# Causal attention: first halves first, key and query parts loaded by halves, zero rows waited for slot by slot

## The chip, the cores and the metric

One Trainium2 chip, all 8 cores, each of which runs the same program on its own data. The time is that of the slowest core, in device microseconds (us). A core has TensorE (PE, matmuls), VectorE (DVE), ScalarE (ACT), GpSimd (POOL), SyncE (SP, which issues the transfers here) and 16 DMA engines.

## The reference, cut to what matters

The program is eight layers on an input of 4 x 1024 x 128. The change touches one of them, causal attention with 16 heads of 8 dimensions, here on sequences of 1024:

```
Q, K, V = (heads(WQ), heads(WK), heads(WV))
score = jnp.einsum('bhqd,bhkd->bhqk', Q, K) / jnp.sqrt(jnp.asarray(D_K, x.dtype))
score = score + mask                                   # causal
score = score - jnp.max(score, axis=-1, keepdims=True)
score = jnp.exp(score)
score = score / jnp.sum(score, axis=-1, keepdims=True)
out = jnp.einsum('bhqk,bhkd->bhqd', score, V)
return out.transpose(0, 2, 1, 3).reshape(B, S, E) @ WO
```

## The kernel before

`causal_attention` takes the 16 heads in four groups of four. A group r and a half of its 1024 queries make a *chunk* (r, half); the list `CHUNKS` gives their order. Queries and keys are split into three bf16 parts each (`first`, `second`, `third`: ScalarE, ScalarE, GpSimd, with VectorE's differences between them), and the nine products of parts are one matmul: `QK` has 72 rows for each group (3 query parts x 3 key parts x 8 dimensions), in one of four slots. Rows of the slot that hold no parts are filled with zeros and ones from the constant `c_pads` (56 rows, four transfers of 896 KB), and the mask for the diagonal, 32 KB, follows them on the same queue.

Group 0 gets its 72 rows through TensorE: a *pick* is three matmuls with a selecting matrix into PSUM, copied by ScalarE or VectorE (L1531, L1659, L1703); there are 8 for the first half of the columns and 8 for the second. Groups 1 to 3 go through HBM: `keep(g)` writes the parts out (L1458, L1459), `load_round(r)` reads them back in six transfers (three of Q, L1400, three of K, L1403). Q parts stand in a group of eight rows each, so a Q transfer has 24 source rows; a K transfer writes the same 8 rows three times, and its source is `of_part.unsqueeze(0).broadcast_to([PARTS, HD, GROUP])`: three copies outermost.

For each chunk:

1. *Scores.* TensorE writes 128 queries x up to 512 keys into one of three PSUM banks (L1556, on the diagonal L1559 adds the mask); VectorE takes the row maximum (L1731). A chunk of the first half has 11 of these, one of the second half 27; 152 in all.
2. *Turn.* The maxima of the chunk are put together (L1736), transposed by TensorE (L1564) and split by VectorE into three bf16 parts in five operations (L1738, L1712, L1718, L1720, L1716).
3. *Maxima rows.* SyncE writes the three parts, 4 KB each, into rows of Q's slot (`maxima(g)`, L1453), so that the next matmul subtracts the maximum.
4. *Second products.* TensorE forms the transposed scores with it (`second`, L1594), in another ring of three banks, after a wait for the maxima rows of its chunk; ScalarE takes the exponentials (L1676), 152 in all, 11 or 27 for a chunk; GpSimd clears the upper triangle (L1499).
5. *Values.* TensorE multiplies by V with a column of ones (L1610); GpSimd lays a group's V out in `VS`. ScalarE copies the sums out (L1667). In a *normal* TensorE transposes them (L1578) and VectorE divides (L1743, L1746).

The last steps are the output projection and the sum with X (L1749, L1752). `CausalOrder.lay` plans the work ahead from estimated costs and writes one list, `order.pe`, that TensorE runs through strictly in order: scores, turns and normals as one ring of three banks, second products and values between them. ScalarE, VectorE and GpSimd follow in the same order. SyncE has an order written out by hand: `keep(1)`, `keep(2)`, `load_round(1)`, `keep(3)`, `maxima(0)`, `load_round(2)`, `maxima(1)`, `load_round(3)`, then the other maxima.

## Time and profile before

| what | us |
| --- | --- |
| median of 3 runs | 940.28 (939.91 to 963.3) |
| the profiled execution, its own time | 938.91 |
| its span, slowest core (core 4) | 937.2 (cores 925.0 to 937.2) |
| busy over the span: PE / DVE / ACT / POOL | 710.6 / 602.3 / 429.1 / 417.2 |
| L1731, 152 row maxima on DVE: busy | 91.0 |
| L1676, 152 exponentials on ACT: busy | 76.3 |
| first score on PE, last value written by the stage | 243.5, 395.1 |

Rows below are of core 4. A row of a timeline has its start and duration in us, the line of the kernel, what is written and read, and how many instructions are merged (x9). The bracket is the idle time of the engine ahead of it and what ended that. Durations of merged instructions overlap a little. A row of a DMA view gives the bytes in a stretch, and the queue's packet time as a share of 16 engines.

### The profile page before, as it was taken

Reading aid. Unit: us, or ns where it says so; the run is one execution under the profiler, and the core shown is the slowest. Engines: PE = TensorE matmul, PEld = TensorE weight load, DVE = VectorE, ACT = ScalarE, POOL = GpSimd, SP = SyncE. Lnnn points to the kernel's source line nnn. Section 1 sums busy time; section 2 is a strip of 40 time slices with the busy share of each in tenths; the row PEclk is TensorE's granted clock in tenths of the full one; section 3 lists DMA queues with packets and bytes.
Section 4 is the critical chain, followed back from the end, with each engine's and each line's share of the span. In section 5 each row is a group of like instructions: output and inputs, shape, how many; then the busy total and the mean of one; then the engine's idle time right before and its main releaser. Section 6 shows DMA issues by size and latency. Waiting matters only on the chain. (4 is left out here: it accounts for less than half of the span.)

```text
span 937.2 us, 14556 instructions; the slowest of 8 cores (925.0 to 937.2 us)
## 1 busy us (share of the span) xinstructions
PE 710.6 (76%) x5084; PEld 406.8 (43%) x5084; DVE 602.3 (64%) x1227; ACT 429.1 (46%) x854; POOL 417.2 (45%) x358
## 2 busy tenths in 40 slices
PE   3388687777679999869887898766566666888776
PEld 1011355454333343336665577542223333575465
DVE  4499534634499894277746585448899957747523
ACT  4544123323236667447643575436433414644542
POOL 3297202203011231379803785121699729814821
PEclk9689989987899999999989899989598898999888
DMA  5872000005611000011100011001466311100110
GB/s 151 259 199 67 11 1 23 12 1 125 153 53 53 2 2 2 25 41 37 36 13 13 12 36 37 1 17 48 159 202 211 102 54 23 36 13 12 24 24 12
DMA packets 19246, 53.85 MB, mean 57 GB/s; under 512 B 4223, under 2 KB 7231, under 8 KB 18223
## 3 DMA queue, kind: packets, MB, share of 16 engines
q1 hardware_dynamic: 19175, 52.94, 19.9%
q8 instruction: 41, 0.67, 0.3%
q14 instruction: 30, 0.25, 0.1%
HBM read 44.00 MB, written 1.64 MB: 49 GB/s over the span
## 5 line engine op out<-in xcount | busy, mean ns | idle before, releaser
L1731 DVE TENSOR_REDUCE causal_peak_parts<-psum 128x1 f32<-128x512 f32 (+3 forms) x152 | 91.0, 653 | 18.8 <-PE psum L1559 15.0
L1676 ACT ACTIVATE arena<-psum 128x512 f32<-128x512 f32 (+1 forms) x152 | 76.3, 583 | 40.2 <-PE psum L1594 40.0
L2497 POOL TENSOR_TENSOR arena<-arena,w_minus_half 128x16 f32<-128x16 f32 x27 | 78.6, 2910 | 34.2 <-DVE arena L2350 34.2
L1499 POOL TENSOR_SCALAR_AFFINE_SELECT arena<-arena 128x128 f32<-128x128 f32 (+2 forms) x88 | 30.2, 345 | 121.0 <-ACT arena L1676 117.5
L987 POOL TENSOR_TENSOR arena<-arena 128x1024 f32<-128x1024 f32 (+1 forms) x32 | 73.9, 2335 | 20.4 <-POOLq L680 13.8
L2240 ACT ACTIVATE arena<-psum,arena 128x128 f32<-128x128 f32 x208 | 56.6, 383 | 56.4 <-DVE arena L2366 56.4
L1986 PE MATMUL psum<-weights_layers,arena 128*128 128x512 f32 x108 | 59.1, 674 | 17.4 <-DVE arena L2339 10.1
L1556 PE MATMUL psum<-arena 128*128 128x512 bf16 (+3 forms) x192 | 57.9, 347 | 10.6 <-DMA causal_mask<-in_c_causal 6.2
L982 ACT ACTIVATE psum<-arena,weights_later 128x1024 f32<-128x1024 f32 x32 | 35.7, 1118 | 54.2 <-DVE arena L1016 52.3
L2492 POOL TENSOR_TENSOR arena<-arena 128x1024 f32<-128x1024 f32 x23 | 54.1, 2354 | 7.6 <-DVE arena L2339 7.6
L3255 PE MATMUL psum<-w_identb 128*128 128x512 bf16 x162 | 44.6, 429 | 12.5 <-PEq L581 3.8
L2506 POOL TENSOR_TENSOR arena<-arena 128x1024 f32<-128x1024 f32 x27 | 51.3, 1901 | 3.8 <-POOL arena L2500 3.5
L2358 DVE COPY arena<-psum 128x512 f32<-128x512 f32 x26 | 18.0, 691 | 53.9 <-PE psum L2003 53.7
L1594 PE MATMUL psum<-arena 128*128 128x512 bf16 (+3 forms) x192 | 50.0, 333 | 2.6 <-ACT arena L1676 2.4
L1016 DVE TENSOR_TENSOR_SCAN arena<-psum,arena 128x644 f32<-128x644 f32 x32 | 49.7, 1553 | 0.0
L216 POOL TENSOR_TENSOR ln_rstd<-ln_var,w_minus_half 128x4 f32<-128x4 f32 x16 | 16.3, 1016 | 72.6 <-DVE ln_var L141 72.6
L953 PE MATMUL psum<-arena,m_sel 96*128 96x132 bf16 x64 | 17.4, 362 | 40.7 <-DVE arena L1024 29.8
L971 PE MATMUL psum<-arena,weights_first 128*128 128x512 f32 (+1 forms) x128 | 47.4, 499 | 0.8 <-DVE arena L1024 0.8
L2735 POOL TENSOR_SCALAR arena<-arena 128x2 f32<-128x2 f32 (+2 forms) x11 | 2.1, 192 | 103.1 <-DVE arena L2695 103.1
L2215 ACT ACTIVATE arena<-psum 128x1024 f32<-128x1024 f32 x27 | 28.3, 1049 | 38.6 <-PE psum L1986 38.6
L317 POOL TENSOR_TENSOR arena<-arena 128x1024 f32<-128x1024 f32 (+1 forms) x17 | 37.6, 2220 | 14.8 <-DMA arena<-scan_rows_small 14.8
L347 DVE TENSOR_TENSOR_SCAN arena<-psum,arena 128x1024 f32<-128x1024 f32 x16 | 36.5, 2284 | 7.7 <-POOL arena L317 7.6
(367 smaller groups left out, 1744.0 us busy)
## 6 DMA issues: line engine op xcount, KB each, us to landing
arena<-scan_rows_large SPq DMA_DIRECT2D x32, 512.0 KB, 4.4
arena<-scan_rows_small SPq DMA_DIRECT2D x32, 256.0 KB, 4.3
arena<-arena SPq DMA_DIRECT2D x54, 130.0 KB, 2.4
arena<-in_c_pads SPq DMA_DIRECT2D x4, 896.0 KB
weights_layers<-in_pack_layers SPq DMA_DIRECT2D x1, 3378.0 KB, 20.8
weights_later<-in_pack_later SPq DMA_DIRECT2D x1, 2094.5 KB, 12.3
arena<-causal_parts_q SPq DMA_DIRECT2D x9, 192.0 KB
arena<-causal_parts_k SPq DMA_DIRECT2D x9, 192.0 KB
```

The lines of the kernel that those rows point to most:

```text
L971: mm = pe.matmul(bank[6 + c][:, span], k.ident, weight[:, i % 2, c * BANK:(c + 1) * BANK][:, span], start=False, stop=i % J == J - 1, skip ...
L987: pool.tensor_tensor(inputs[i % 4][:, span], lane(k, i % LANES)[:, span], DU[:, i // J, span], ALU.mult).then_inc(input_up.sem, 1)
L1016: dve.tensor_tensor_scan(state[:, i % 2, PRE:], decay(i)[:, PRE:], inputs[i % 4][:, PRE:], carry[:, i % 2:i % 2 + 1], ALU.mult, ALU.add).t ...
L1556: mm = pe.matmul(o, QK[:, r, 0, q_columns(hh, qt * P, P)], QK[:, r, 1, col + part_of * BANK:col + part_of * BANK + size], start=True, stop ...
L1594: mm = pe.matmul(o, QK[:, r, 1, col + kt * P:col + (kt + 1) * P], QK[:, r, 0, q_columns(hh, lo, size)], start=True, stop=True)
L1676: act.activation(probs_of(t)[:, heads[0]:heads[0] + len(heads), lo - half * BANK:hi - half * BANK], place, ACT.Exp, scale=SCALE).then_inc( ...
L1731: dve.tensor_reduce(part[:, heads[0]:heads[0] + len(heads), qt, part_of:part_of + 1].rearrange("p h a -> p (h a)"), place[:, 0:len(heads) ...
L1986: mm = pe.matmul(bank[pair_of(i) + m], columns(i), w["wqkv"][:, m * INNER:(m + 1) * INNER], start=True, stop=True)
L2240: e = act.activation(PR[:, s, h, :], two(3)[:, h * P:(h + 1) * P], ACT.Exp, bias=LOW[:, s, h:h + 1])
L2492: pool.tensor_tensor(COS[s4], COS[s4], SIN[s4], ALU.add).then_inc(ready2.sem, 1)
L2497: pool.tensor_tensor(RN[:, s4, :], SS[:, s4, :], k.minus_half[:, 0:2 * HEADS], ALU.pow).then_inc(rn_in.sem, 1)
L2506: pool.tensor_tensor(heads, heads, RN[:, s4, :].unsqueeze(2).broadcast_to([P, 2 * HEADS, HD]), ALU.mult).then_inc(rot.sem, 1)
```

## The change

`CHUNKS` begins with the first halves of groups 0, 1 and 2, then come the second halves 0, 1, 2, 3 and the first half of 3. Key parts lie by halves like the query parts (`columns`), and a half of a group is written out in one transfer (`keep(g, half)`) and loaded in four (`load_half`: one of Q, three of K). Only the first half of group 0 is picked through TensorE; its second half is loaded. The zero rows stay 56 for each slot, and score matmuls keep 128 rows (`USED = P`), but each slot's zero rows have a semaphore of their own and are waited for with the slot. The maxima go to rows 72 to 74. Each of the three parts of a turn is sent on as soon as it is there, and the split takes four operations. `VS` has two buffers. ScalarE waits for the kept halves at its third tile. The planner has other costs.

```
-    CHUNKS = [(0, 0), (0, 1), (1, 0), (1, 1), (2, 0), (2, 1), (3, 1), (3, 0)]
+    CHUNKS = [(0, 0), (1, 0), (2, 0), (0, 1), (1, 1), (2, 1), (3, 1), (3, 0)]
...
-                act = max(act, pe + 0.25, value_end[tile - 4] + 0.2 if tile >= 4 else 0.0) + 0.2 + cols * 0.00084
-                act_end.append(act)
+                act = max(act, pe + 0.25, value_end[tile - 4] + 0.2 if tile >= 4 else 0.0) + 0.05 + cols * 0.00084
+                act_end.append(act + 0.12)
...
-                    cost = 0.15 + cols * 0.00104 if step[0] == "score" else 1.5
+                    cost = 0.08 + cols * 0.00104 if step[0] == "score" else 1.5
...
-    PEAK = 96
+    PEAK = ROWS
+    USED = P
...
-            sp.dma_start(QK[ROWS:P, s, :, :], k.dram["c_pads"]).then_inc(cleared.sem, 16)
+            sp.dma_start(QK[ROWS:USED, s, :, :], k.dram["c_pads"]).then_inc(padded[s].sem, 16)
...
-        def load_round(sp, r):
+        def load_half(sp, r, half):
 
-            sp.wait_ge(written[r].sem, written[r].at(48))
+            sp.wait_ge(written[r][half].sem, written[r][half].at(16))
+            cols = columns(0, half * BANK)
+            of_q = kept[r, half, 0].rearrange("c (e h) t -> (c e) (h t)", e=HD)
+            sp.dma_start(QK[0:ROWS, r, 0, cols], of_q.unsqueeze(0).broadcast_to([PARTS, PARTS * HD, IN * BANK])).then_inc(loaded[r][half].sem, 16)
             for a in range(PARTS):
-                rows = slice(a * PARTS * HD, (a + 1) * PARTS * HD)
-                sp.dma_start(QK[rows, r, 0, :].rearrange("p (n x) -> p n x", n=HALVES),
-                             kept_q[r].rearrange("n c (e h) t -> (c e) n (h t)", e=HD)).then_inc(loaded[r].sem, 16)
-                of_part = kept_k[r, a].rearrange("(e h) t -> e (h t)", e=HD)
-                sp.dma_start(QK[rows, r, 1, :], of_part.unsqueeze(0).broadcast_to([PARTS, HD, GROUP])).then_inc(loaded[r].sem, 16)
+                of_part = kept[r, half, 1, a].rearrange("(e h) t -> e (h t)", e=HD)
+                sp.dma_start(QK[a * PARTS * HD:(a + 1) * PARTS * HD, r, 1, cols],
+                             of_part.unsqueeze(0).broadcast_to([PARTS, HD, IN * BANK])).then_inc(loaded[r][half].sem, 16)
...
-                keep(1)
-                keep(2)
-                load_round(sp, 1)
-                keep(3)
+                for half in range(HALVES):
+                    for count in (first, second, third):
+                        sp.wait_ge(count.sem, count.at(2 * half + 2))
+                    if half == 0:
+                        for g in range(1, GROUPS):
+                            keep(g, 0)
+                        load_half(sp, 1, 0)
+                load_half(sp, 2, 0)
+                for g in range(GROUPS):
+                    keep(g, 1)
                 maxima(0)
-                load_round(sp, 2)
+                load_half(sp, 0, 1)
                 maxima(1)
-                load_round(sp, 3)
-                for g in range(2, len(CHUNKS)):
+                load_half(sp, 3, 0)
+                load_half(sp, 1, 1)
+                maxima(2)
+                load_half(sp, 2, 1)
+                load_half(sp, 3, 1)
+                for g in range(3, len(CHUNKS)):
                     maxima(g)
...
-                        if r and i == order.last_score[c - 1] + 1 and CHUNKS[c - 1][0] < r:
-                            pe.wait_ge(loaded[r].sem, loaded[r].at(16 * 2 * PARTS))
+                        if c and i == order.last_score[c - 1] + 1:
+                            for half in range(CHUNKS[c][1] + 1):
+                                if (r, half) not in arrived:
+                                    arrived.append((r, half))
+                                    pe.wait_ge(loaded[r][half].sem, loaded[r][half].at(LOADS))
+                                    pe.wait_ge(padded[r].sem, padded[r].at(16))
...
-                    dve.wait_ge(s1_free.sem, s1_free.at(n + 1))
-                    dve.tensor_copy(lowb[:, 0, :], low[:, 0, :]).then_inc(split.sem, 1)
...
+                    maxima = place[0:IN * PER_HALF, 0:P]
+                    dve.tensor_scalar(lowb[:, 0, :], maxima, -1.0, None, ALU.mult).then_inc(split.sem, 1)
+                    dve.wait_ge(split.sem, split.at(PARTS * g + 1))
+                    dve.scalar_tensor_tensor(out=low[:, :], in0=maxima, scalar=-1.0, in1=lowb[:, 0, :], op0=ALU.mult, op1=ALU.subtract).then_inc(s1_free.sem, 1)
```

What SyncE issues at the start of the stage, before: the picks' matrices, the pads (four), the mask (the rows between are the layer norm's), then the kept writes of groups 1 and 2 and the first transfers of round 1.

```order
L1360 DMA causal_pick<-in_c_pick 128x1728
L1362 DMA arena<-in_c_pads 56x8192 x4
L161 ISA x29
L163 ISA x7
L101 UNCONDITIONAL_BRANCH
L1439 UNCONDITIONAL_BRANCH
L1443 DMA causal_mask<-in_c_causal 128x128
L1458 DMA causal_parts_q<-arena 32x3x512 x2
L1459 DMA causal_parts_k<-arena 32x3x1024
L1458 DMA causal_parts_q<-arena 32x3x512 x2
L1459 DMA causal_parts_k<-arena 32x3x1024
L1400 DMA arena<-causal_parts_q 24x2x2048
L1403 DMA arena<-causal_parts_k 24x1x4096
```

And after:

```order
L1362 DMA causal_pick<-in_c_pick 128x1728
L1364 DMA arena<-in_c_pads 56x8192 x4
L161 ISA x29
L163 ISA x7
L101 UNCONDITIONAL_BRANCH
L1440 UNCONDITIONAL_BRANCH
L1444 DMA causal_mask<-in_c_causal 128x128
L1455 DMA causal_parts_kept<-arena 32x6x512 x3
L1402 DMA arena<-causal_parts_kept 72x1x2048
L1405 DMA arena<-causal_parts_kept 24x1x2048 x3
L1402 DMA arena<-causal_parts_kept 72x1x2048
L1405 DMA arena<-causal_parts_kept 24x1x2048 x3
```

The mask stays behind the four pads; the kept writes are now three halves in three transfers, and a load is one Q transfer into 72 rows and three K transfers into 24.

What SyncE issues further on, before, from the kept write of group 3: `low_parts` are the maxima rows, first of chunk 0, then of chunk 1, and the six loads between them are round 2.

```order
L1458 DMA causal_parts_q<-arena 32x3x512 x2
L1459 DMA causal_parts_k<-arena 32x3x1024
L1453 DMA arena<-causal_low_parts 1x16x128 x3
L1400 DMA arena<-causal_parts_q 24x2x2048
L1403 DMA arena<-causal_parts_k 24x1x4096
L1400 DMA arena<-causal_parts_q 24x2x2048
L1403 DMA arena<-causal_parts_k 24x1x4096
L1400 DMA arena<-causal_parts_q 24x2x2048
L1403 DMA arena<-causal_parts_k 24x1x4096
L1453 DMA arena<-causal_low_parts 1x16x128 x3
```

And after, from load (2,0): then the kept second halves, maxima 0, load (0,1), maxima 1, loads (3,0) and (1,1), maxima 2.

```order
L1402 DMA arena<-causal_parts_kept 72x1x2048
L1405 DMA arena<-causal_parts_kept 24x1x2048 x3
L1455 DMA causal_parts_kept<-arena 32x6x512 x4
L1451 DMA arena<-causal_low_parts 1x16x128 x3
L1402 DMA arena<-causal_parts_kept 72x1x2048
L1405 DMA arena<-causal_parts_kept 24x1x2048 x3
L1451 DMA arena<-causal_low_parts 1x16x128 x3
L1402 DMA arena<-causal_parts_kept 72x1x2048
L1405 DMA arena<-causal_parts_kept 24x1x2048 x3
L1402 DMA arena<-causal_parts_kept 72x1x2048
L1405 DMA arena<-causal_parts_kept 24x1x2048 x3
L1451 DMA arena<-causal_low_parts 1x16x128 x3
```

Before, a whole round (two halves) stands between the maxima of chunks 0 and 1, issued after the first and ahead of the second, and round 3 in the same way ahead of chunk 2's; now one half load stands between the first two and two half loads ahead of the third.

In `order.pe` the first second product of chunk 0 stands after 22 scores (before: 21), that of chunk 1 after 33 (before: 48) and that of chunk 2 after 43 (before: 78); after the last score 54 second products follow (before: 48). The place of chunk 2's first one on TensorE in the change, where L1571 are scores, L1574 the mask added to the four heads' diagonal blocks, L1608 second products and L1624 values:

```order
L1571 MATMUL psum<-arena 128x512
L1608 MATMUL psum<-arena 128x256 x2
L1624 MATMUL psum<-arena 32x384 x4
L1571 MATMUL psum<-arena 128x512 x2
L1608 MATMUL psum<-arena 128x256 x2
L1571 MATMUL psum<-arena 128x512
L1608 MATMUL psum<-arena 128x128 x4
L1571 MATMUL psum<-arena 128x256
L1574 MATMUL psum<-causal_mask,w_identb 128x128
L1571 MATMUL psum<-arena 128x256
L1574 MATMUL psum<-causal_mask,w_identb 128x128
L1608 MATMUL psum<-arena 128x512
```

The 128x128 row at L1608 is chunk 1's last, and the 128x512 row after it is chunk 2's first: 43 scores stand ahead of it, ten of them chunk 3's, and all others behind it. In the list before, chunk 2's first stands 35 scores further on.

## Rows read from the trace of the kernel before

**Rows 1.** By stretch: stretch, its length, PE, PEld, DVE, ACT, POOL busy (instructions), PEclk, DMA.
```profile
275.00:282.00 7.00, 4.78 (x27) 1.99 (x27) 6.66 (x18) 0.00 (x0) 0.00 (x0) 0.85 0.07 13
...
340.00:361.00 21.00, 20.89 (x159) 8.38 (x156) 18.21 (x37) 12.62 (x25) 2.91 (x8) 1.00 0.01 1
361.00:387.00 26.00, 24.33 (x178) 8.02 (x177) 3.33 (x12) 22.43 (x48) 9.67 (x29) 1.00 0.01 2
```

**Rows 2.** Waits of PE, 243 to 400: total, times, longest, us.
```profile
PE psum L1556 <- DMA causal_mask<-in_c_causal: 6.2, 1, 6.2
```

**Rows 3.** Timeline of SyncE's queue: start, us, what it issues.
```profile
217.88 2.82 SPq L1362 DMA_DIRECT2D arena<-in_c_pads  x4
224.88 0.36 SPq L1443 DMA_DIRECT2D causal_mask<-in_c_causal  x1
...
244.19 0.30 SPq L1400 DMA_DIRECT2D arena<-causal_parts_q  x1
...
280.27 0.54 SPq L1400 DMA_DIRECT2D arena<-causal_parts_q  x1
...
283.48 0.69 SPq L1403 DMA_DIRECT2D arena<-causal_parts_k  x1
286.67 78.92 SPq L1453 DMA_DIRECT2D arena<-causal_low_parts  x18
```

**Rows 4.** Instructions on tile causal_low_parts, the maxima's rows.
```profile
DMA to landing us min/median/max: 1.6/1.7/6.8
```

**Rows 5.** DMA view, 291.1 to 292.7, then 242 to 243.
```profile
DMA packets 15, 0.12 MB, mean 77 GB/s; under 512 B 0, under 2 KB 0, under 8 KB 0
...
q1 hardware_dynamic: 15, 0.12, 18.2%
...
DMA packets 288, 0.31 MB, mean 312 GB/s; under 512 B 60, under 2 KB 216, under 8 KB 288
```

**Rows 6.** VectorE by line, 224 to 400: busy us, mean ns, idle before.
```profile
L1731 DVE TENSOR_REDUCE causal_peak_parts<-psum 128x1 f32<-128x512 f32 (+3 forms) x152 | 91.0, 653 | 18.8 <-PE psum L1559 15.0 <-PE psum L1556 2.6
...
L1746 DVE TENSOR_TENSOR arena<-psum,causal_inverses 128x128 f32<-128x128 f32 x8 | 2.3, 292 | 0.3
...
L1743 DVE RECIPROCAL causal_inverses<-psum 128x16 f32<-128x16 f32 x8 | 2.0, 247 | 21.8 <-PE psum L1578 21.8
...
L1712 DVE CAST causal_low_parts<-causal_low 16x128 bf16<-16x128 f32 x8 | 1.8, 220 | 0.8
```

**Rows 7.** Timeline of VectorE: start, us, instruction, number, idle before it.
```profile
244.64 1.91 DVE L1731 TENSOR_REDUCE causal_peak_parts<-psum 128x4 f32<-128x512 f32 x3 [6.63 <-PE psum L1559]
...
254.72 0.69 DVE L1731 TENSOR_REDUCE causal_peak_parts<-psum 128x1 f32<-128x512 f32 x1 [0.23 <-PE psum L1559]
...
256.93 0.27 DVE L1738 TENSOR_SCALAR causal_low<-psum 16x128 f32<-16x128 f32 x1
...
258.26 4.85 DVE L1731 TENSOR_REDUCE causal_peak_parts<-psum 128x1 f32<-128x512 f32 x8
...
274.95 0.17 DVE L1736 TENSOR_TENSOR causal_top<-causal_peak_parts 128x16 f32<-128x16 f32 x1
...
278.31 5.13 DVE L1731 TENSOR_REDUCE causal_peak_parts<-psum 128x2 f32<-128x512 f32 x9
...
360.47 0.69 DVE L1731 TENSOR_REDUCE causal_peak_parts<-psum 128x1 f32<-128x512 f32 x1 [0.34 <-PE psum L1559]
...
394.41 0.69 DVE L1752 TENSOR_TENSOR X<-X,psum 128x512 f32<-128x512 f32 x1 [1.25 <-PE psum L1582]
```

**Rows 8.** Timeline of TensorE, its first score.
```profile
243.52 0.27 PE L1556 MATMUL psum<-arena 128*128 128x128 bf16 x1 [6.24 <-DMA causal_mask<-in_c_causal]
```

**Rows 9.** Timeline of ScalarE in the tail, and of GpSimd.
```profile
363.90 3.61 ACT L1676 ACTIVATE arena<-psum 128x512 f32<-128x512 f32 x7 [0.60 <-PE psum L1594]
...
225.47 0.95 POOL L1478 MEMSET Z<- 128x1024 f32 x1
...
228.78 1.16 POOL L1485 TENSOR_TENSOR arena<-arena 128x512 bf16<-128x512 f32 x1 [2.09 <-ACT arena L1648]
```

More of the change, by code:

```diff
@@ L1354, in causal_attention @@
     cleared, picks_loaded = k.count("causal_cleared"), k.count("causal_picks_loaded")
+    padded = [k.count(f"causal_padded{s}") for s in range(SLOTS)]
     pick_mem = ExitStack()
@@ L1443, in _ @@
                 sp.dma_start(mask[:, :], k.dram["c_causal"]).then_inc(cleared.sem, 16)
-                for count in (first, second, third):
-                    sp.wait_ge(count.sem, count.at(len(CH)))
                 def maxima(g):
                     r, half = CHUNKS[g]
-                    sp.wait_ge(split.sem, split.at(4 * g + 4))
                     for a in range(PARTS):
-                        into = QK[PEAK + a:PEAK + a + 1, r, 0, q_columns(0, half * BANK)].rearrange("a (p c) -> a p c", p=IN * PER_HALF)
+                        sp.wait_ge(split.sem, split.at(PARTS * g + a + 1))
@@ L1453, in maxima, with keep @@
+                        into = QK[PEAK + a:PEAK + a + 1, r, 0, columns(0, half * BANK)].rearrange("a (p c) -> a p c", p=IN * PER_HALF)
                         sp.dma_start(into, lowb[:, a, :]).then_inc(peaks_in.sem, 16)
-                def keep(g):
+                def keep(g, half):
                     rows = slice(g * IN * HD, (g + 1) * IN * HD)
-                    for half in range(HALVES):
-                        sp.dma_start(kept_q[g, half].rearrange("a q t -> q a t"), parts[rows, 0, :, half * BANK:(half + 1) * BANK]).then_inc(written[g].sem, 16)
-                    sp.dma_start(kept_k[g].rearrange("a q t -> q a t"), parts[rows, 1]).then_inc(written[g].sem, 16)
@@ L1461, in _ @@
-                keep(1)
-                keep(2)
-                load_round(sp, 1)
-                keep(3)
+                    sp.dma_start(kept[g, half].rearrange("m a q t -> q (m a) t"),
+                                 parts[rows, :, :, half * BANK:(half + 1) * BANK].rearrange("q m a t -> q (m a) t")).then_inc(written[g][half].sem, 16)
+                for half in range(HALVES):
[5 more added lines that the diff above has]
+                        load_half(sp, 1, 0)
@@ L1499, in cap_probs @@
                     pool.affine_select(place, place, [[0, len(heads)], [1, P]], ALU.is_ge, 0.0, base=0, channel_multiplier=-1).then_inc(capped.sem, 1)
+                pool.wait_ge(ready.sem, ready.at(4))
+                for vs in VS:
+                    pool.memset(vs[:, :, :, HD:HD + 1], 1.0).then_inc(ready.sem, 1)
                 values(0)
-                ends = {max(t for t, (c, _) in enumerate(TILES_OF) if CHUNKS[c][0] == r): r for r in range(GROUPS - 1)}
+                values(1)
+                ends = {t: c for c, t in enumerate(order.last_tile[0:-2])}
                 for kind, at in order.pe:
@@ L1614, in _ @@
                 pe.wait_ge(picks_loaded.sem, picks_loaded.at(16))
-                for n in range(len(PICKS) // 2):
+                for n in range(len(PICKS)):
                     pick(n)
                 pe.wait_ge(left.sem, left.at(len(CH)))
-                pe.wait_ge(ready.sem, ready.at(4))
+                pe.wait_ge(ready.sem, ready.at(6))
                 pe.wait_ge(cleared.sem, cleared.at(16 * CLEARED))
-                wait_picked(pe, len(PICKS) // 2)
-                picks = list(range(len(PICKS) // 2, len(PICKS)))
+                pe.wait_ge(padded[0].sem, padded[0].at(16))
+                wait_picked(pe, len(PICKS))
                 last_but_one = order.pe.index(("ring", N - 2))
@@ L1628, in _ @@
                     elif kind == "ring":
-                        if picks and at > 2:
-                            pick(picks.pop(0))
-                        if full[at] == ("score", order.last_score[0] + 1):
-                            while picks:
-                                pick(picks.pop(0))
-                            wait_picked(pe, len(PICKS))
                         ring_step(at)
@@ L3185, in more_constants_attention @@
     pads = np.zeros((P - 72, 2, 4 * SEQ), dtype=np.float32)
-    pads[24:27, 1] = 1.0
+    pads[0:3, 1] = 1.0
     c["c_pads"] = bf16(pads)
```

86 lines of the change are left out of this document (39 added, 47 removed).

## The prediction

> **What bounds the kernel now.** The change touches one stage, the causal attention, 224.6 to 395.1 us of a 937.2 us span. I read it by stretches first [rows 1]: the reader is to see that from 243.5 us VectorE is busy over most of the time until 361, and that ScalarE takes over after it (22.4 of 26 us from 361 to 387). So the stage is a chain of three: until 243.5 a wait, then 152 row maxima on VectorE, then a tail of exponentials on ScalarE. Until 361.2 what delays the next maximum delays the end; what runs on ScalarE there does not, unless TensorE, which works through one list of scores, "second" products (the transposed scores that ScalarE exponentiates) and value products, stands still in front of one.
>
> The waits come next [rows 2]. TensorE waits 6.2 us, put down to the mask, and VectorE's 6.6 us ahead of its first maximum are the same wait [rows 7]. SyncE's queue tells why [rows 3]: the mask, 32 KB, is issued at 224.88 behind four transfers of 896 KB of zero rows. A small transfer that meets an empty queue lands in 1.7 us; the longest of its kind needed 6.8 [rows 4], with round 3's loads, issued from 280.27 to 284.2, ahead of it in the queue [rows 3]. So a transfer waits for what was issued before it on the DMA engines that both use.
>
> Last, which DMA engines those are. At 291.1 to 292.7 only K loads of round 3 are left, and they move 77 GB/s at 18.2% of 16 engines [rows 5]: three engines. Their source has the three copies outermost. The kept writes of 32 rows run at 312 GB/s [rows 5], four times that, so they are spread over far more engines, and the 6.8 us above say that the maxima's 16 pieces, too, partly stand on the three: each of them waits for its share there.
>
> **The change part by part.** I follow the stage with these durations: a maximum 0.60 us (91.0 us over 152 [rows 6]); a turn 1.33 us now (256.93 to 258.26 [rows 7]), and 1.1 after, since one 0.22 us cast of five operations goes [rows 6]; a "normal" 0.54 us (the reciprocal 0.25, the product 0.29 [rows 6]).
>
> *Start: nothing gained.* Waiting for zero rows slot by slot frees the first score from slots 1 to 3, but the mask still stands behind all four pad transfers (the order above shows it), so VectorE starts at 244.64 as before [rows 7].
>
> *Second-half picks gone.* 24 matmuls and 8 ScalarE copies leave chunk 0. Before, its 11 maxima ran from 244.64 to 255.4 [rows 7]; back to back they take 11 x 0.60 = 6.6, so they end at 251.2: 4.2 us early.
>
> *Chunk 1 is now (1,0) and needs its load.* Its kept write stands first behind the mask and is 192 KB where round 1's was 384; SyncE got round 1's at 244.2 [rows 3]. 0.19 MB at 312 GB/s are 0.6 us, so 243.6. A half load is one Q transfer of 288 KB and three K of 96 KB, 589,824 bytes. All of it has a source with the three copies outermost. On three engines it takes 589,824 B / 77 GB/s = 7.7 us. With 1.7 us until something lands: 253.0. From TensorE's first score (243.52 [rows 8]) to VectorE's first maximum (244.64 [rows 7]) are 1.1 us, so VectorE goes on at 254.1, idle 2.9 us.
>
> The Q transfer is the open price: the trace has no Q load in this form. Its nearest rows are the K loads (same broadcast, three engines) and the old Q loads (24 rows outermost, no copies). I take the K loads' price, since the source is the same in form; the other end is rival B. The Trainium skill speaks against this form: "DMA: Bandwidth & Descriptors", section "Rules for kernel authors", says that an outermost dimension of c below 16, such as a leading broadcast of c copies, keeps the whole transfer on at most c engines. The K loads' 18.2% agrees. By that rule the sum is mine; without it, that of rival B.
>
> *Chunk 1, and maxima behind loads.* Its 11 maxima and a turn: 254.1 + 6.6 + 1.1 = 261.8. The parts of chunk 0's maxima are split near 256.5, but on the three engines their rows stand behind load (2,0) (253.0 + 7.7 = 260.7) and four kept writes (4 x 0.6 = 2.4): 263.1. The first two "second" products stand in TensorE's list ahead of chunk 2 and hold it: TensorE at 263.3, VectorE at 264.4, idle 2.6.
>
> *Chunk 2 and ten scores of chunk 3.* 11 maxima and a turn: 272.1. Load (0,1) lands at 263.1 + 7.7 = 270.8, in time, and chunk 1's maxima right behind it. Ten more maxima, a turn, a normal: 6.0 + 1.1 + 0.5, so 279.7 with 43 maxima done. Before, 38 maxima were done at 274.9, two more by 277 and the 43rd was the third in the row that starts at 278.31: 280.0 [rows 7]. The gain of the picks is used up.
>
> *Here is the loss.* The next "second" product is chunk 2's first. Its maxima are split near 276, but SyncE has issued loads (3,0) and (1,1) ahead of them: 270.9 + 2 x 7.7 = 286.3. TensorE goes on at 286.5, VectorE at 287.6: idle 7.9 us. Queued behind it on TensorE are all remaining scores, so VectorE waits, and ScalarE with it. Later loads (2,1) and (3,1) end near 302; chunk 3's maxima, split near 301, are needed near 305. No further stall.
>
> *The rest.* From the 43rd to the 152nd maximum before: 361.2 - 280.0 = 81.2 us [rows 7]. After: one turn less (it is already done) and four cheaper ones, 1.33 + 4 x 0.22 = 2.2 less, 79.0. The last maximum ends at 287.6 + 79.0 = 366.6: 5.4 late. The planner's new costs leave the same work; I take its stalls as before, bounds 2 us either way.
>
> *Tail.* In the new list 54 exponentials, not 48, follow the last score (counted in the list). ScalarE takes 0.52 us for one (3.61 us for 7 [rows 9]): +3.1 us, if ScalarE bounds it, as it does now [rows 1]; 0 if the six fit into its 3.6 idle us.
>
> *Costed at nothing:* the second value buffer (its extra clear of 0.95 us on GpSimd, now the first clear's length, ends before the first third part is due at 228.78 [rows 9]; were it later, the picks would start up to 1 us later and still wait for the mask), earlier kept writes (behind the pads either way), ScalarE's new wait for the kept halves (they land by 263, before its ninth exponential; without that cover it would stop the tail's work, not VectorE).
>
> *Sum:* +5.4 + 3.1 = +8.5. A half-speed clock after the new 7 us gap is the other unknown: at 275 to 282, with a gap before it, the mean granted clock was 0.85 (a mix of the levels of 1.2 and 2.4 GHz), at 340 to 361 it was 1.00 [rows 1]; 0 to 2 us, I take none. Against the profiled 938.9 that is 947.4; the median of the runs is 1.4 higher, so **949 us**.
>
> **The rivals.**
> A (forecast): three engines carry Q and K, +8.5.
> B, not slower: the Q load spreads over 12 engines as the old ones (24 rows) did. Then the three carry 72 + 288 KB a half load, 368,640 B / 77 = 4.8 us. Load (1,0) lands at 250.1, VectorE goes on at 251.3; chunk 0's maxima land near 257.5, loads (3,0) and (1,1) end near 274.5, chunk 2's maxima just after, all in time. VectorE has 43 maxima at about 275.5, 4.5 early, ends 6.7 early, and the tail takes 3.1 back: -3.6, 937 us. Chunk 2's maxima have five half loads ahead of them, so the loss is gone at 8.5 / 5 = 1.7 us less for each, below 6.0. For it: the old Q loads. Against: the source's form.
> C, slower by over 2%: the half load takes 10.5 us. Round 3's load went out from 280.27 [rows 3], and the maxima behind it landed at 286.67 + 6.8 = 293.5 [rows 3, 4]. In these 13.2 us three engines carried a quarter of Q's and all of K's 576 KB, 737,280 B: 56 GB/s, with twelve engines crowding them at first. At that rate a half load takes 10.5 us: 5 x 2.8 = 14 us more, and chunk 3's maxima come 1.5 late: 964 us. It decides from 9.7 us a half load (2% is 10 us above A). Against: nothing but short kept writes crowds the three now, and 1.7 of the 13.2 us are the first landing.
> D, the wait at the start goes as the slot waits say (mask early): the maxima could begin near 238 (244.64 less the 6.63 us idle ahead [rows 7]), but chunk 1 still waits for 253.0: 949 us as in A.
>
> **How the numbers follow.** A and D 0.63, B 0.20, C 0.13, rest 0.04. The range 936 to 960 holds A with its bounds (-5 to +6), B, and C's near side; A's own range is 943 to 955. A measurement tells about 2% from no change, 19 us: faster than 921.5 has 0.02, slower than 959 has 0.14 (C and a little of A), the rest is within.
>
> **What would show it.** In the DMA view, 18 to 20% of 16 engines for most of 245 to 300; half loads of 7 to 8 us; landing times of the maxima's rows of 6 to 10 us for chunks 0 and 2; TensorE waits at L1571 for the mask (6 us), then for load (1,0) (3 us); at L1608 for maxima rows (3 and 6 to 8 us, the second near 280); VectorE idle there; 54 exponentials after the last maximum, near 367. It is wrong if the DMA share is near 75% in the loads (B), or if TensorE starts before 243.

## The result and the profile after

The changed kernel takes **956.61 us** (median; 950.04, 955.94, 957.27, 957.57), the kernel before beside it 940.1: a ratio of 1.0166 [1.0108, 1.0225], 1.7% slower, by an interval that runs from 1.1 to past 2%. The profiled execution takes 950.04 us, its span on the slowest core (now core 6) 948.3; before it was 938.91 and 937.2. From the end of the picks on VectorE to the last value of the stage takes 153.9 to 157.1 us before, by core, and 167.5 to 170.7 after: 11.2 to 16.7 us more on the same core, 13.7 in the median. The two slowest cores are less far apart: core 6 needs 168.1 after, core 4 157.1 before, and these 11.0 us are all of the 11.1 us by which the profiled executions differ. Of the other 2.7 us, 2.2 are hidden there because core 4 before waited 6.6 us for the mask and core 6 after 4.4. On the three chips of the last experiments (from `mask1` on, in the order below) the clock of some cores was lowered in many executions; the runs there are read by the stage on cores whose mean granted clock is 0.90 or more, not by their times.

| what | before | after |
| --- | --- | --- |
| span of the slowest core | 937.2 | 948.3 |
| end of the picks to first row maximum | 6.6 | 4.4 |
| first row maximum to last row maximum | 116.5 | 125.6 |
| last row maximum to last value | 33.9 | 38.1 |

The rows that answer to [rows 6], from the page: line, engine, number, busy us and mean ns, idle time of the engine before them and what ended most of it.

```profile
L1738 DVE TENSOR_REDUCE causal_peak_parts<-psum 128x1 f32<-128x512 f32 (+3 forms) x152 | 90.1, 652 | 28.0 <-PE psum L1574 25.2
...
L1571 PE MATMUL psum<-arena 128*128 128x512 bf16 (+3 forms) x185 | 55.7, 348 | 12.4 <-DMA arena<-causal_parts_kept 4.7
...
L1608 PE MATMUL psum<-arena 128*128 128x512 bf16 (+3 forms) x182 | 47.0, 332 | 13.8 <-DMA arena<-causal_low_parts 11.6
```

The maxima cost what they cost (90.1 us after, 91.0 before), but VectorE stands idle ahead of them for 28.0 us, where it was 18.8. The waits of TensorE, 236 to 420 us (total, times, longest), answer to [rows 2]:

```profile
PE psum L1608 <- DMA arena<-causal_low_parts: 11.6, 2, 7.5
PE psum L1571 <- DMA arena<-causal_parts_kept: 4.7, 1, 4.7
PE psum L1571 <- DMA causal_mask<-in_c_causal: 4.4, 1, 4.4
```

Three new waits, 16.3 us, and the old one for the mask stays. Where they stand on TensorE (start, us, line, number, the idle time ahead and what ended it):

```profile
252.34 0.29 PE L1571 MATMUL psum<-arena 128*128 128x128 bf16 x1 [4.66 <-DMA arena<-causal_parts_kept]
...
263.44 1.03 PE L1608 MATMUL psum<-arena 128*128 128x512 bf16 x2 [4.08 <-DMA arena<-causal_low_parts]
...
289.75 0.61 PE L1608 MATMUL psum<-arena 128*128 128x512 bf16 x1 [7.52 <-DMA arena<-causal_low_parts]
```

The first is load (1,0), the second chunk 0's maxima rows, the third chunk 2's. VectorE behind it, the timeline that answers to [rows 7]:

```profile
242.83 6.13 DVE L1738 TENSOR_REDUCE causal_peak_parts<-psum 128x4 f32<-128x512 f32 x11 [4.41 <-PE psum L1574]
...
253.41 1.33 DVE L1738 TENSOR_REDUCE causal_peak_parts<-psum 128x4 f32<-128x512 f32 x2 [4.24 <-PE psum L1574]
...
260.69 0.18 DVE L1743 TENSOR_TENSOR causal_top<-causal_peak_parts 128x16 f32<-128x16 f32 x1
265.36 0.69 DVE L1738 TENSOR_REDUCE causal_peak_parts<-psum 128x4 f32<-128x512 f32 x1 [4.50 <-PE psum L1574]
...
274.59 0.33 DVE L1743 TENSOR_TENSOR causal_top<-causal_peak_parts 128x16 f32<-128x16 f32 x1
...
280.98 2.48 DVE L1738 TENSOR_REDUCE causal_peak_parts<-psum 128x1 f32<-128x512 f32 x4 [0.21 <-PE psum L1571]
291.04 0.69 DVE L1738 TENSOR_REDUCE causal_peak_parts<-psum 128x2 f32<-128x512 f32 x1 [7.57 <-PE psum L1574]
...
295.61 0.25 DVE L1749 RECIPROCAL causal_inverses<-psum 128x16 f32<-128x16 f32 x1
...
365.94 2.48 DVE L1738 TENSOR_REDUCE causal_peak_parts<-psum 128x1 f32<-128x512 f32 x4 [0.54 <-PE psum L1574]
...
405.87 0.69 DVE L1758 TENSOR_TENSOR X<-X,psum 128x512 f32<-128x512 f32 x1 [2.17 <-PE psum L1597]
```

The gaps of 4.24, 4.50 and 7.57 us are the three waits. The reciprocal at 295.61 is the *normal* behind the next five maxima. What the transfers did is in SyncE's queue, against [rows 3]:

```profile
225.29 0.36 SPq L1444 DMA_DIRECT2D causal_mask<-in_c_causal  x1
...
242.29 0.83 SPq L1402 DMA_DIRECT2D arena<-causal_parts_kept  x1
...
267.68 2.43 SPq L1451 DMA_DIRECT2D arena<-causal_low_parts  x3
270.16 0.75 SPq L1402 DMA_DIRECT2D arena<-causal_parts_kept  x1
...
276.52 1.90 SPq L1451 DMA_DIRECT2D arena<-causal_low_parts  x3
```

in the landing times of the maxima's rows, against [rows 4]:

```profile
DMA to landing us min/median/max: 1.6/1.9/11.9
```

and by stretch, against [rows 1] (start:end, length, busy us of PE, PEld, DVE, ACT, POOL, PEclk, share of 16 DMA engines, GB/s):

```profile
264.00:265.00 1.00, 1.00 (x9) 0.73 (x7) 0.00 (x0) 0.87 (x1) 0.00 (x0) 0.50 0.20 82
265.00:267.00 2.00, 1.78 (x11) 0.98 (x10) 1.26 (x2) 1.99 (x5) 0.58 (x2) 0.56 0.19 80
271.00:273.00 2.00, 1.84 (x20) 0.84 (x18) 1.48 (x4) 0.00 (x0) 0.35 (x1) 1.00 0.10 22
272.70:303.70 31.00, 22.51 (x167) 9.47 (x171) 20.46 (x40) 12.42 (x25) 8.80 (x25) 0.89 0.19 77
275.00:277.00 2.00, 1.95 (x17) 0.77 (x16) 1.91 (x5) 1.95 (x5) 1.42 (x6) 1.00 0.19 80
284.00:291.00 7.00, 1.25 (x6) 0.80 (x7) 0.00 (x0) 0.60 (x1) 0.00 (x0) 0.73 0.19 79
291.00:294.00 3.00, 3.00 (x21) 0.58 (x19) 1.94 (x3) 0.60 (x1) 0.58 (x2) 0.50 0.19 78
291.00:305.00 14.00, 12.97 (x95) 4.74 (x94) 11.62 (x22) 6.04 (x12) 4.60 (x13) 0.89 0.17 68
...
368.00:396.00 28.00, 25.59 (x182) 8.16 (x186) 2.75 (x10) 25.23 (x53) 9.65 (x30) 1.00 0.01 1
```

While a half load runs, 16 engines are busy at 0.19 and move 77 to 80 GB/s: three engines, as in [rows 5]. Four half loads follow one another from 272.7 to 303.7, 31.0 us. From 284 to 291 VectorE does nothing while the three still work off loads (3,0) and (1,1); chunk 2's rows, issued at 276.52, are behind them.

### The profile page after: what moved, and what is told of

Same layout as the page of the kernel before. It is cut to its first block and busy times, and to the rows that moved or that the text cites. A ratio compares the mean times of both kernels' runs of the same rounds, so it can differ in the third digit from the quotient of the medians.

```text
span 948.3 us, 14502 instructions; the slowest of 8 cores (941.1 to 948.3 us)
## 1 busy us (share of the span) xinstructions
PE 709.1 (75%) x5041; PEld 405.6 (43%) x5060; DVE 599.8 (63%) x1219; ACT 423.9 (45%) x846; POOL 419.7 (44%) x364
## 5 line engine op out<-in xcount | busy, mean ns | idle before, releaser
L1738 DVE TENSOR_REDUCE causal_peak_parts<-psum 128x1 f32<-128x512 f32 (+3 forms) x152 | 90.1, 652 | 28.0 <-PE psum L1574 25.2
L1571 PE MATMUL psum<-arena 128*128 128x512 bf16 (+3 forms) x185 | 55.7, 348 | 12.4 <-DMA arena<-causal_parts_kept 4.7
L1608 PE MATMUL psum<-arena 128*128 128x512 bf16 (+3 forms) x182 | 47.0, 332 | 13.8 <-DMA arena<-causal_low_parts 11.6
L3261 PE MATMUL psum<-w_identb 128*128 128x512 bf16 x162 | 47.2, 448 | 12.4 <-PEq L2831 3.8
## 6 DMA issues: line engine op xcount, KB each, us to landing
weights_later<-in_pack_later SPq DMA_DIRECT2D x1, 2094.5 KB, 10.5
```

The costliest lines, as they stand in the source:

```text
L1571: mm = pe.matmul(o, QK[0:USED, r, 0, columns(hh, qt * P, P)], QK[0:USED, r, 1, columns(hh, part_of * BANK, size)], start=True, stop=True)
L1738: dve.tensor_reduce(part[:, heads[0]:heads[0] + len(heads), qt, part_of:part_of + 1].rearrange("p h a -> p (h a)"), place[:, 0:len(heads) ...
L3261: pe.matmul(k.bank[7].rearrange("p (n c) -> p n c", n=4), k.identb, k.identb.unsqueeze(1).broadcast_to([P, 4, P]), start=True, stop=True)
```

## The experiments

The theory is that Q and K loads keep to three DMA engines and that the maxima's rows wait behind them. Its rivals are that the loss lies in the new order of the work, in the mask, in the planner's costs, or in the place of two loads in the queue.

### `wide`: the same four transfers with 24 and 8 rows outermost

The rows of a slot are put in another order, so that copies no longer stand outermost in a source; number, size and place in the queue of the transfers stay. The picks' matrix follows.

```
-            sp.dma_start(QK[0:ROWS, r, 0, cols], of_q.unsqueeze(0).broadcast_to([PARTS, PARTS * HD, IN * BANK])).then_inc(loaded[r][half].sem, 16)
+            sp.dma_start(QK[0:ROWS, r, 0, cols], of_q.unsqueeze(1).broadcast_to([PARTS * HD, PARTS, IN * BANK])).then_inc(loaded[r][half].sem, 16)
-            for a in range(PARTS):
-                of_part = kept[r, half, 1, a].rearrange("(e h) t -> e (h t)", e=HD)
-                sp.dma_start(QK[a * PARTS * HD:(a + 1) * PARTS * HD, r, 1, cols],
-                             of_part.unsqueeze(0).broadcast_to([PARTS, HD, IN * BANK])).then_inc(loaded[r][half].sem, 16)
+            of_k = kept[r, half, 1].rearrange("a (e h) t -> e a (h t)", e=HD)
+            for c in range(PARTS):
+                sp.dma_start(QK[c * PARTS * HD:(c + 1) * PARTS * HD, r, 1, cols], of_k).then_inc(loaded[r][half].sem, 16)
...
-    of = np.where(mm == 0, col // 8 % 3, col // 24)
-    c["c_pick"] = bf16(((col % 8 == e) & (h == head) & (of == part)).astype(np.float32)).reshape(P, -1)
+    of = np.where(mm == 0, col // 24, col % 3)
+    c["c_pick"] = bf16(((col % 24 // 3 == e) & (h == head) & (of == part)).astype(np.float32)).reshape(P, -1)
```

> The changed kernel with the 72 rows of a slot in another order (part of Q, dimension, part of K), so that the same four transfers of a half load have 24 and 8 rows outermost in their source instead of three copies. Bytes, number of transfers, order and waits stay. Theory (three DMA engines carry the loads, and scores and maxima rows wait behind them): a half load takes 2 to 3 us, the waits of TensorE for load (1,0) (4.7 us) and for maxima rows (11.6 us) fall to under 2 us in all, the time from the first row maximum to the stage's end falls from 163.7 to about 148 us, the kernel comes to 939 to 943 us. Rival (bytes and the shared memory set the pace, whatever engines carry them): half loads stay at 7 to 8 us, the waits stay over 12 us, the kernel stays at 950 to 958 us.

Measured: 936.76 us, some 2 us below what was expected, ratio to before 0.9974 [0.9949, 0.9999]. TensorE's waits on transfers, core 6, then the landing of the maxima's rows, three stretches, and VectorE at chunk 2 and behind it:

```profile
PE psum L1570 <- DMA causal_mask<-in_c_causal: 6.3, 1, 6.3
...
PE psum L1570 <- DMA arena<-causal_parts_kept: 0.4, 1, 0.4
```

```profile
DMA to landing us min/median/max: 1.6/1.7/2.8
```

```profile
250.00:262.00 12.00, 8.75 (x57) 3.84 (x57) 11.57 (x24) 2.63 (x4) 0.49 (x2) 0.95 0.61 178
...
260.60:270.20 9.60, 8.54 (x64) 3.56 (x65) 7.71 (x16) 6.11 (x14) 3.92 (x12) 1.00 0.31 96
...
275.00:281.00 6.00, 5.95 (x53) 2.81 (x54) 5.79 (x10) 4.01 (x8) 2.39 (x6) 1.00 0.55 182
```

```profile
260.66 1.29 DVE L1737 TENSOR_REDUCE causal_peak_parts<-psum 128x4 f32<-128x512 f32 x2
...
270.24 1.29 DVE L1737 TENSOR_REDUCE causal_peak_parts<-psum 128x1 f32<-128x512 f32 x2
...
276.21 5.47 DVE L1737 TENSOR_REDUCE causal_peak_parts<-psum 128x1 f32<-128x512 f32 x9 [0.20 <-PE psum L1570]
281.60 0.25 DVE L1748 RECIPROCAL causal_inverses<-psum 128x16 f32<-128x16 f32 x1
...
351.75 2.48 DVE L1737 TENSOR_REDUCE causal_peak_parts<-psum 128x1 f32<-128x512 f32 x4 [0.54 <-PE psum L1573]
```

The first wait shrinks to 0.4 us (0 to 1.3 over the cores), the other two are gone, and no row needs more than 2.8 us to land. The DMA share is 0.61 from 250 to 262, where the kept writes run beside the loads, and 0.55 from 275 to 281, where loads (2,1) and (3,1) run; in the changed kernel it was 0.19. First to last maximum takes 107.6 us, against 125.6 after and 116.5 before (medians of the eight cores: 107.8, 125.1 and 115.3). So the rest of the change, new order and all, gains 8.9 us until the last maximum on the slowest cores, 7.5 by the medians, and the row order of the loads' sources takes it away and more: 20 us lie between the two medians of the times. The tail is long here too (37.2 us), which is why so little is left of the gain at the end.

The Trainium skill, "DMA: Bandwidth & Descriptors", section "Rules for kernel authors", asks for a dimension whose size is a multiple of 16 outermost, and speaks against a leading broadcast. The trace agrees as far as it goes: 3 outermost, 0.19 of 16 engines; 24 and 8 outermost, 0.55. No run here has a multiple of 16 outermost.

### `q24`: Q alone in three transfers of 24 rows

```
-            sp.dma_start(QK[0:ROWS, r, 0, cols], of_q.unsqueeze(0).broadcast_to([PARTS, PARTS * HD, IN * BANK])).then_inc(loaded[r][half].sem, 16)
+            for a in range(PARTS):
+                sp.dma_start(QK[a * PARTS * HD:(a + 1) * PARTS * HD, r, 0, cols], of_q).then_inc(loaded[r][half].sem, 16)
...
-    LOADS = 16 * (1 + PARTS)
+    LOADS = 16 * 2 * PARTS
```

> The changed kernel with the Q transfer of a half load issued as three transfers of 24 source rows, as before the change; K's three stay. Theory: only K's 288 KB and a quarter of Q's stay on the three engines, 4.8 us a half load; the wait for load (1,0) falls from 4.7 to 1 to 2 us, that for maxima rows from 11.6 to under 2 us; the kernel comes to 941 to 946 us, a little above the form in which K is spread too. Rival (bytes set the pace): no change, 950 to 958 us. Rival (SyncE's issue time, six transfers instead of four, about 3.7 instead of 3.0 us): the waits move to the queue and stay over 10 us.

Measured: 944.73 us, ratio 1.0052 [1.0032, 1.0073]. The time is as expected, the waits are longer than expected (core 3):

```profile
PE psum L1609 <- DMA arena<-causal_low_parts: 3.6, 1, 3.6
PE psum L1572 <- DMA arena<-causal_parts_kept: 2.9, 1, 2.9
```

Of the 16.3 us of waits 6.5 stay, 40%; by B's own estimate of a quarter of Q on the three engines, these still carry 368,640 of 589,824 bytes, 62%. First to last maximum is 117.1 us, the tail 38.1. This is rival B's spread of Q, made by hand: it gives 945 and not the 937 us that B said.

### `late`: chunk 2's maxima rows ahead of loads (3,0) and (1,1)

```
+                maxima(2)
                 load_half(sp, 3, 0)
                 load_half(sp, 1, 1)
-                maxima(2)
```

> The changed kernel with the maxima rows of chunk 2 issued ahead of loads (3,0) and (1,1) instead of behind them. Theory (the 7.5 us wait near 281 is a place in the queue): this wait goes, the other two stay, the time from the first row maximum to the stage's end falls by 7 us to about 157, the kernel is 6 to 8 us faster than the changed one, 943 to 951 us. Rival (the wait comes back where load (1,1) is due, at the start of chunk 4): same as the changed kernel within 2 us, with a new wait of TensorE for a load of 5 us or more.

Measured: 957.37 us, ratio 1.0195 [1.0155, 1.0234]. This missed: nothing is gained. The wait at chunk 2 is gone, two others stand in its place (core 1, TensorE, then SyncE's queue and two stretches):

```profile
298.72 0.39 PE L1571 MATMUL psum<-arena 128*128 128x512 bf16 x1 [2.72 <-DMA arena<-causal_parts_kept]
...
314.20 1.04 PE L1608 MATMUL psum<-arena 128*128 128x512 bf16 x2 [9.09 <-DMA arena<-causal_low_parts]
```

```profile
269.81 10.95 SPq L1451 DMA_DIRECT2D arena<-causal_low_parts  x6
280.80 0.75 SPq L1402 DMA_DIRECT2D arena<-causal_parts_kept  x1
```

```profile
273.00:281.00 8.00, 7.85 (x64) 3.06 (x57) 7.19 (x15) 4.80 (x11) 3.57 (x11) 1.00 0.01 3
283.00:297.00 14.00, 12.65 (x101) 5.42 (x99) 12.89 (x25) 7.14 (x14) 5.37 (x15) 1.00 0.19 77
```

SyncE issues in order, so the loads now wait with it for chunk 2's turn, and the three engines do nothing from 273 to 281 (share 0.01). Then four half loads follow one another at 0.19: load (1,1) is late by 2.7 us at chunk 4, and chunk 3's maxima, behind loads (2,1) and (3,1), by 9.1. The waits add up to 20.3 us where they were 16.3, and from the picks' end to the stage's end it takes 171.2 to 174.6 us by core, where it was 167.5 to 170.7. The rows moved up gain their 7.5 us, and the loads behind them lose the 8 us in which the engines stand dry.

### `oldcosts`: the planner's costs of before

```
-                act = max(act, pe + 0.25, value_end[tile - 4] + 0.2 if tile >= 4 else 0.0) + 0.05 + cols * 0.00084
-                act_end.append(act + 0.12)
+                act = max(act, pe + 0.25, value_end[tile - 4] + 0.2 if tile >= 4 else 0.0) + 0.2 + cols * 0.00084
+                act_end.append(act)
...
-                    cost = 0.08 + cols * 0.00104 if step[0] == "score" else 1.5
+                    cost = 0.15 + cols * 0.00104 if step[0] == "score" else 1.5
...
-                ring_end.append(dve + 0.08)
+                ring_end.append(dve)
```

> The changed kernel with the planner's four costs of before: the same work, 47 second products after the last score instead of 54. Theory (the tail is bound by ScalarE at 0.52 us an exponential): the last row maximum comes at the same time after the first (125.6 us), the tail falls from 38.1 to about 34.5 us, the kernel is 3 to 4 us faster than the changed one. Rival (the exponentials pulled forward hold up the scores, or the tail is not ScalarE's): the last maximum comes 2 us or more later, or the tail stays over 37 us, and the kernel is the same within 1.5 us.

Measured: 950.44 us, ratio 1.0128 [1.009, 1.0166]. 47 exponentials follow the last score, not 54; the tail of the slowest core is 34.5 us (372.03 to 406.54), against 38.1 (over the cores 34.5 to 35.4, against 37.2 to 38.1), and the stretch between first and last maximum is 127.2, against 125.6. So the old costs bring 3.6 us at the tail of the slowest core and take 1.6 before it: the new costs of the change cost about 2 us (2.3 by the medians of the eight cores over the stage). The two intervals overlap, so this is read from the stage, not from the times.

### `mask1` and `mask1_2`: the mask ahead of the zero rows

```
     def clear_first(sp):
+        sp.dma_start(mask[:, :], k.dram["c_causal"]).then_inc(cleared.sem, 16)
...
-                sp.dma_start(mask[:, :], k.dram["c_causal"]).then_inc(cleared.sem, 16)
```

> The changed kernel with the mask issued ahead of the zero rows instead of behind them, so that the first score waits for its own slot's zero rows alone. Theory (chunk 1 waits for a load whose kept write stands behind all zero rows, so an earlier first score gains nothing): TensorE's wait at the first score falls from about 5 us to under 1, the first maximum comes 4 to 5 us after the picks' end earlier than now, the wait for load (1,0) grows from 4.7 to 8 to 10 us, and the kernel is the same as the changed one within 2 us. Rival (the slot waits pay once the mask is out of the way): 4 to 5 us faster than the changed kernel.

> The changed kernel with the mask issued ahead of the zero rows, once more, for a time. Theory: the first score no longer waits, the wait for load (1,0) is 8 to 10 us, from the picks' end to the stage's end 167 to 169 us as in the changed kernel, and the same time as it within 2 us. Rival: 4 us or more faster than the changed kernel.

The changed kernel ran again beside each, on the same chip:

> The changed kernel itself, on the chip of the other runs of this call. Theory and rivals alike: 950 to 958 us, a ratio of 1.011 to 1.022 to the kernel before; in the profile a wait for load (1,0) of 4 to 5 us and two for maxima rows of 9 to 12 us together, and 160 to 165 us from the first row maximum to the stage's end.

> The changed kernel once more, beside the two below on one chip. Theory: from the picks' end to the stage's end 167 to 169 us, the ratio to the kernel before 1.011 to 1.022.

Measured: 964.95 us where the changed kernel itself has 963.06 (`after_again`), and 969.39 where it has 966.34 (`after_2`, ratio to before 1.0132 [1.0062, 1.0201]). Both copies lie above the 950 to 958 us that was expected of `after_again`. The wait for the mask is gone, the next one doubles (core 4 of `mask1`):

```profile
253.08 0.29 PE L1572 MATMUL psum<-arena 128*128 128x128 bf16 x1 [9.01 <-DMA arena<-causal_parts_kept]
```

From the picks' end to the stage's end `mask1` and `mask1_2` take 167.5 to 167.9 us on the cores at 0.90 or more; the changed kernel needs 167.6 to 168.1 on such cores beside the first. So the mask, and with it the wait slot by slot, is worth nothing while load (1,0) comes at its time. This is D.

### `before_q3`: the kernel before with Q loaded in the new form

```
+            for half in range(HALVES):
+                of_q = kept_q[r, half].rearrange("c (e h) t -> (c e) (h t)", e=HD)
+                sp.dma_start(QK[0:ROWS, r, 0, q_columns(0, half * BANK)], of_q.unsqueeze(0).broadcast_to([PARTS, PARTS * HD, IN * BANK])).then_inc(loaded[r].sem, 16)
             for a in range(PARTS):
...
-                sp.dma_start(QK[rows, r, 0, :].rearrange("p (n x) -> p n x", n=HALVES),
-                             kept_q[r].rearrange("n c (e h) t -> (c e) n (h t)", e=HD)).then_inc(loaded[r].sem, 16)
...
-            pe.wait_ge(loaded[r].sem, loaded[r].at(16 * 2 * PARTS))
+            pe.wait_ge(loaded[r].sem, loaded[r].at(16 * (HALVES + PARTS)))
```

> The kernel before, with one part of the change alone: Q loaded with three copies outermost (two transfers of 288 KB a round instead of three of 192), K as it was; chunk order and all else of before. Theory (the three engines cost time only where something behind them is due; before, a round's load had about 40 us): a round's load takes 15 to 17 us instead of 12 to 13, maxima rows of chunk 2 land later than now, no wait of TensorE for a load or for maxima rows grows over 1 us, and the kernel is the same as before within 2 us. Rival (the form of the load costs by itself): 5 us or more slower.

Measured: 957.02 us beside 956.07. On cores 5 and 6 there is one new wait of 2.6 us, where at most 1 was expected:

```profile
259.78 1.03 PE L1595 MATMUL psum<-arena 128*128 128x512 bf16 x2 [2.58 <-DMA arena<-causal_low_parts]
```

Picks to stage end is 157.2 and 157.1 us there, against 154.2 and 154.1 on the same cores before: 3 us, where at most 2 was expected of the whole. Core 4, at 0.901, has 161.1 for 157.1. In the old order the form of Q costs 3 to 4 us; in the new one Q's and K's together cost 16.6 (168.1 us in the changed kernel, 151.5 in `wide`, both core 6).

### `best`: everything together

`wide`, `oldcosts` and the mask first; the zero rows of slot 2 go out after load (1,0), those of slot 3 after the fourth maxima:

```
-        for s in range(SLOTS):
-            sp.dma_start(QK[ROWS:USED, s, :, :], k.dram["c_pads"]).then_inc(padded[s].sem, 16)
+        for s in range(2):
+            pad(sp, s)
...
                         load_half(sp, 1, 0)
+                        pad(sp, 2)
...
-                for g in range(3, len(CHUNKS)):
+                maxima(3)
+                pad(sp, 3)
+                for g in range(4, len(CHUNKS)):
```

> The changed kernel with the rows of a slot in the order of the run wide, the planner's costs of before, the mask issued first, and the zero rows of slots 2 and 3 issued later, behind load (1,0) and behind the maxima of chunk 3. Theory: the first score does not wait (6.3 us in the run wide), kept writes no longer stand behind all zero rows, so no wait for load (1,0); the tail is 3 to 4 us shorter: 925 to 930 us, 1.0 to 1.6% faster than before. Rival (the start gains nothing, as in the changed kernel): 932 to 935 us.

> The combined kernel (rows in the wide order, planner's costs of before, mask first, zero rows of slots 2 and 3 later), once more, for a time. Theory: no wait of TensorE over 1 us for a transfer in the stage, 144 us from the picks' end to the stage's end (before: 154 to 157), 925 to 930 us, 1.0 to 1.6% faster than before. Rival: 932 to 935 us, no faster than the run wide.

> The combined kernel a third time, for a time on a chip whose clock is less often lowered. Theory: 144 to 146 us from the picks' end to the stage's end on a core whose clock is not lowered, no wait over 1 us for a transfer there, 925 to 930 us, 1.0 to 1.6% faster than before. Rival: 932 to 935 us.

Measured: 950.84 us beside 956.07, 952.5 beside 955.14 (ratio 1.007 [0.9991, 1.015]), 951.67 beside 954.42. The one interval shows no gain, and the 925 to 930 us expected was not the median of any of the three. In the third run two executions had all eight cores at 0.90 or more: 928.36 and 928.70 us; the one such execution of the kernel before on that chip took 939.22. Picks to stage end takes 143.7 to 145.5 us on all eight cores of the first of them, against 153.9 to 157.1 before. That is some 10 us of 939, seen in the stage of each core, not established by an interval. In that run (core 4) VectorE waits 0.96 us ahead of its first maximum, and the longest gap that a transfer makes after it is 1.71, a wait of TensorE of 1.4 us where none over 1 was expected:

```profile
242.20 6.13 DVE L1744 TENSOR_REDUCE causal_peak_parts<-psum 128x4 f32<-128x512 f32 x11 [0.96 <-PE psum L1580]
...
256.95 0.69 DVE L1744 TENSOR_REDUCE causal_peak_parts<-psum 128x1 f32<-128x512 f32 x1 [1.71 <-PE psum L1580]
```

## Why the prediction was right, and where it was off

The direction, the cause and all three places of the loss were forecast; the size was too small. Forecast for the median 949, measured 956.6, inside the range of 936 to 960 but beyond A's own 943 to 955: of the 16.5 us between the medians 8.7 were forecast. For the profiled execution 947.4 was forecast and 950.04 measured, and that they are so close is in part luck: from the first maximum to the last value the terms below are 4.7 us short (159.0 for 163.7), and 2.2 of these are made up by the mask, for which core 6 waited less after than core 4 before. By terms, each from VectorE's timeline above:

| term | forecast | measured |
| --- | --- | --- |
| chunk 0, 11 maxima | 6.6 | 6.1 |
| wait for load (1,0) (with the turn's first operation) | 2.9 | 4.4 |
| chunk 1 with a turn | 7.7 | 7.5 |
| wait for chunk 0's maxima rows | 2.6 | 4.5 |
| chunk 2 with a turn | 7.7 | 9.6 |
| ten maxima of chunk 3, a turn, a normal | 7.6 | 8.5 |
| wait for chunk 2's maxima rows | 7.9 | 7.6 |
| the other 109 maxima | 79.0 | 77.4 |
| first to last maximum | 122.0 | 125.6 |
| tail | 37.0 | 38.1 |

- **Start: nothing gained.** Right: the mask still ends the wait, 4.4 us on core 6 (4.5 on the same core before). `mask1` shows that a gain there would have been lost at load (1,0).
- **The half load on three engines, 7.7 us.** Right: four in a row took 31.0 us at 0.19 of 16 engines, 7.75 each. `wide` shows that the source's form is the cause.
- **"idle 2.9 us" for load (1,0): mis-sized, 4.4.** Counted from the first maximum, SyncE issued the load 0.5 us later than forecast (242.29 for 242.83, where 243.6 for 244.64 was said), it needed 10.0 us until TensorE went on, not 9.4, and chunk 0 was 0.5 us shorter.
- **"idle 2.6" at chunk 0's maxima: mis-sized, 4.5.** From load (1,0) to these rows it took 11.1 us (252.34 to 263.44) where load (2,0) and four kept writes were put at 10.1; and VectorE went on 1.9 us after TensorE, not 1.1, since two second products stand ahead of the scores (1.03 us at 263.44) and run while the granted clock is lowered (0.50 from 264 to 265, which is 1.2 of 2.4 GHz, and 0.56 from 265 to 267).
- **"11 maxima and a turn" for chunk 2, 7.7 us: the step that failed most, 9.6.** I let VectorE run back to back there. But second products and values of chunk 0 stand between these scores in TensorE's list, and VectorE waits for TensorE. It isn't the clock: in `wide` the same piece takes 9.6 us (260.66 to 270.24) at a granted clock of 1.00, with no wait for a transfer. Ten maxima of chunk 3 with turn and normal take 8.4 us there, 8.5 here, so that term is the same step.
- **The loss at chunk 2's maxima: right in kind**, and 7.6 us for 7.9 is partly luck, since both sides of the difference were off by over 5 us. TensorE went on with the rows 46.9 us after the first maximum, where the rows were to land at 41.7, for the loads went out at 270.16 into engines that had run dry (share 0.10 from 271 to 273): SyncE had waited for chunk 1's turn until 267.68. The slowest row needed 11.9 us to land, where 6 to 10 was said. VectorE was 5.6 us late with its 43rd maximum (40.6 us after the first, not 35.1).
- **The rest, 79.0: too large, and "I take none" for the clock does not hold.** 77.4 us are 1.6 less than said, but two errors stand in them. In `wide`, which has the same list and no gap there, the same 109 maxima take 75.6 us (from 278.6, 2.4 into the row at 276.21, to 354.23). So the gap costs 1.8 us behind its end. It does so at once: the first five maxima need 4.6 us up to the normal at 295.61, where five back to back take 3.0, and TensorE's granted clock is 0.50 from 291 to 294; from that normal to the last maximum it is 72.8 us, and 72.6 in `wide` (from 281.60). That lies within the 0 to 2 us that the prediction allowed. Whether it is all the clock's, or partly that TensorE had to fill its banks again, no run separates.
- **Tail: right in kind**, 38.1 us for 37.0. With 47 exponentials it is 34.5, so seven more cost 3.6, 0.51 each (2.7 on the core with the shortest tail); ScalarE is busy for 25.2 of 28 us.
- **"the median of the runs is 1.4 higher": wrong**, 6.6. The three other executions are 5.9 to 7.5 us longer than the profiled one, with a mean granted clock of 0.890 to 0.897 on their slowest cores against 0.903. It is the slowest core that is late in them: the medians of their eight cores are 945.4 to 949.8 us, against 946.6. I took the offset of the kernel before as if it belonged to the chip. Whether the gaps bring the clock down more often was not tried.

The rivals. B asked for Q on 12 engines: it is not so here, and where Q went out in that form the time was 945, since load (1,0) and chunk 2's rows were "all in time" only on paper (waits of 2.9 and 3.6 us). C's 964 is as near to the median as A's 949, but not by C's cause, since a half load needed 7.75 us and not 10.5. D gives the same stage as A, as forecast.

## What to carry to other kernels

Read in the trace how many DMA engines a form of transfer keeps busy before making more of it or issuing it later: with a broadcast of three copies outermost it was three here, and the small transfers behind it waited for what these three still had to do. Moving them in the queue only moved the wait; another row order, with the same bytes and the same number of transfers, took it away. And a chain "so many maxima times so many us" holds only where the engine that feeds them has nothing else in its list: count what stands between.

## What the runs showed that was not expected

- Taking loads from before a needed transfer cost more than it gave (`late`: waits 20.3 us for 16.3), as the in-order queue left three engines idle for 8 us.
- The planner's costs alone were worth about 2 us, in opposite directions ahead of and behind the last score (+1.6 and -3.6).
- The gap of 7.5 us had a price of its own behind it: TensorE's granted clock was 0.50 from 291 to 294, and the 109 maxima behind it took 1.8 us more than in `wide`, nearly all of it in the first five.
